# A graph layer with a routed expert layer: the dense stage in another order

### Which function is being tuned?

```python
def conv(h, W, b, src, dst):                       # mean of the neighbours' projected rows
    msgs = (h @ W.T + b)[src]
    return segment_sum(msgs, dst) / maximum(segment_sum(ones, dst), 1)[:, None]

h = layernorm(x)
inputs = concat([conv(h, W_in, b_in, src, dst), conv(h, W_out, b_out, dst, src)])
i_r, i_i, i_n = split(inputs @ W_ih.T + b_ih, 3)
h_r, h_i, h_n = split(h @ W_hh.T + b_hh, 3)
new = tanh(i_n + sigmoid(i_r + h_r) * h_n)
z = sigmoid(i_i + h_i)
x1 = x + (1 - z) * h + z * new
f = layernorm(x1)
p = softmax(relu(f @ router_w1 + router_b1) @ router_w2 + router_b2)      # 6 experts
w, which = top_k(p, 2); w = softmax(w)
out = x1 + sum over the two: w * (relu(relu(f @ w1[e] + b1[e]) @ w2[e] + b2[e]) @ w3[e] + b3[e])
```

### Which lines change?

Everything is in the dense stage.

- ScalarE instead of VectorE makes the normalised rows `h`, and beside them `xh = x + h`, so that VectorE's last step on a tile is one instruction and not two. Loads of tile t are issued when tile t-2 has been turned, and not when its new rows are done.
- The key that the one-hots are compared with is made one bucket ahead; the bucket bounds are read into registers once and kept.
- VectorE makes the one-hots of the next bucket before the new rows of this tile, and the low half of the next tile's a part in the middle of them, ahead of the routing.
- TensorE runs the next bucket sum between the router's first product and its scores; the list products of a pair come a pair later, so a third list follows the loop.
- Routing has 13 linked steps for 17 (two tiles in one instruction where there were two). ScalarE's stores of a pair move from the end of the pass to the beginning of the next.
- The steps of the mean's flags, of tile b and of the places are regrouped.

The diff, cut to its core:

```diff
             def load_tile(r, o):
-                jj = o % 2
-                act.wait_ge(S["x_used"], r * 2 + (o + 1))
-                for t_, src_ in ((x_t, x_tiles), (mean_a_t, means_tiles)):
-                    act.dma_start(t_[:, jj, :], src_[bass.ds(r * 2 + o, 1), :, :].rearrange("a p d -> (a p) d")
+                jj, t_ = o % 2, r * 2 + o
+                if not (isinstance(r, int) and o < 2):
+                    act.wait_ge(S["tile_a_turned"], t_ - 1)
+                    act.wait_ge(S["h_tile_ready"], t_ - 1)
+                    act.sem_inc(S["turn"], 1)
+                for tile, src_ in ((x_t, x_tiles), (mean_a_t, means_tiles)):
+                    act.dma_start(tile[:, jj, :], src_[bass.ds(t_, 1), :, :].rearrange("a p d -> (a p) d")
                                   ).then_inc(x_landed[jj], 16)
 
+            def node_rows(r, o):
+                jj, t_ = o % 2, r * 2 + o
+                act.wait_ge(x_landed[jj], r * 32 + (o // 2 * 32 + 32))
+                act.sem_inc(S["turn"], 1)
+                act.wait_ge(S["x_used"], t_ + 1)
+                act.sem_inc(S["turn"], 1)
+                a.activation(h_t[:, jj, :], x_t[:, jj, :], ACT.Identity, scale=rstd[:, bass.ds(t_, 1)],
+                             bias=mean_scaled[:, bass.ds(t_, 1)])
+                a.activation(xh_t[:, jj, :], x_t[:, jj, :], ACT.Identity, scale=rstd_plus[:, bass.ds(t_, 1)],
+                             bias=mean_scaled[:, bass.ds(t_, 1)]).then_inc(S["h_tile_ready"], 1)
 
...
             def scores(q):
-                for tt in range(2):
-                    act.wait_ge(S["shifted_ready"], q * 2 + (tt + 1))
-                    a.activation(prob[:, tt, 0:NE], logits[:, tt, :], ACT.Exp, bias=rt[:, 2 + tt:3 + tt],
-                                 accum_out=rt[:, 4 + tt:5 + tt]).then_inc(S["exp_ready"], 1)
+                act.wait_ge(S["shifted_ready"], q + 1)
+                a.activation(prob[:, :, 0:NE], logits[:], ACT.Exp).then_inc(S["exp_ready"], 1)
                 act.wait_ge(S["prob_gap_ready"], q + 1)
                 a.activation(rt[:, 10:12], rt[:, 8:10], ACT.Exp).then_inc(S["gap_exp_ready"], 1)
 
...
+            def pair_body(q, first=False):
                 out_mean(q, 2)
+                if not first:
+                    store_routed(q - 1)
+                store_x1(q)
+                node_rows(q, 3)
+                load_tile(q, 4)
                 rz_values(q, 2)
+                tile_a(q, 3)
                 turned_pair(q)
+                routing(q)
                 new_values(q, 2)
-                tile_a(q, 3)
-                load_tile(q, 4)
-                routing(q)
+                node_rows(q, 4)
+                load_tile(q, 5)
                 out_mean(q, 3)
                 rz_values(q, 3)
                 tile_a(q, 4)
+                new_values(q, 3)
                 scores(q)
-                store_routed(q)
-                new_values(q, 3)
-                load_tile(q, 5)
-                store_x1(q + 1)
+
+            pair_body(0, True)
+            with act.Fori(1, NB // 2 - 1) as q:
+                pair_body(q)
             last = NB // 2 - 1
+            store_routed(last - 1)
+            store_x1(last)
...
-            def node_rows(r, o):
-
-                jj, j = o % 2, r * 2 + o
-                v.wait_ge(x_landed[jj], r * 32 + (o // 2 * 32 + 32))
-                e.tensor_scalar(h_t[:, jj, :], x_t[:, jj, :], moments[:, bass.ds(j, 1), 0], rstd[:, bass.ds(j, 1)],
-                                ALU.subtract, ALU.mult).then_inc(S["h_tile_ready"], 1)
+            def scale_rows():
+                e.scalar_tensor_tensor(out=mean_scaled, in0=moments[:, :, 0], scalar=-1.0, in1=rstd[:],
+                                       op0=ALU.mult, op1=ALU.mult)
+                e.tensor_scalar(rstd_plus, rstd[:], 1.0, None, ALU.add).then_inc(S["rows_scaled"], 1)
 
...
             def out_means(r, o):
 
-                bucket_mean(1, r * 2 + o, 0, mean_b[:])
-                e.tensor_copy(flags[:, 0:2], has_edge[:, :, bass.ds(r * 2 + o, 1)].rearrange("p a b -> p (a b)")
-                              ).then_inc(S["flags_ready"], 1)
+                j = r * 2 + o
+                v.wait_ge(S["bucket_done"], j + (NB + 1))
+                e.tensor_scalar(inv_count[:, 0:1], counts[0][:, 0:1], 1.0, None, ALU.max).then_inc(S["inv_step"], 1)
+                e.tensor_scalar(flags[:, 1:2], counts[0][:, 0:1], 1.0, None, ALU.min)
+                v.wait_ge(S["inv_step"], j * 2 + (2 * NB + 1))
+                e.reciprocal(inv_count[:, 1:2], inv_count[:, 0:1]).then_inc(S["inv_ready"], 1)
+                e.tensor_copy(flags[:, 0:1], has_edge[:, bass.ds(j, 1)]).then_inc(S["flags_ready"], 1)
+                v.wait_ge(S["inv_ready"], j + (NB + 1))
+                e.tensor_scalar(inv_count[:, 2:3], inv_count[:, 1:2], 1.0 / LO_SCALE, None, ALU.mult
+                                ).then_inc(S["inv_step"], 1)
+                v.wait_ge(S["inv_step"], j * 2 + (2 * NB + 2))
+                v.wait_ge(S["hi_mean_ready"], j + (NB + 1))
+                e.scalar_tensor_tensor(out=mean_b[:], in0=sums[0][:, D:2 * D], scalar=inv_count[:, 2:3],
+                                       in1=hi_mean[:], op0=ALU.mult, op1=ALU.add).then_inc(S["evac_done"], 1)
 
...
+                if between is not None:
+                    tile_a_low(r, between)
                 v.wait_ge(S["new_ready"], j1)
                 next_(e.tensor_tensor(new_t, new_t, h_t[:, jj, :], ALU.subtract))
                 next_(e.scalar_tensor_tensor(out=new_t, in0=gates[:, D:2 * D], scalar=1.0, in1=new_t,
                                              op0=ALU.add, op1=ALU.mult))
                 v.wait_ge(S["out_landed"], r * 16 + (o // 2 * 16 + 16))
                 v.sem_inc(S["turn"], 1)
-                next_(e.scalar_tensor_tensor(out=x1[:, jj, :], in0=new_t, scalar=0.5, in1=x_t[:, jj, :],
-                                             op0=ALU.mult, op1=ALU.add))
-                next_(e.tensor_tensor(x1[:, jj, :], x1[:, jj, :], h_t[:, jj, :], ALU.add))
+                e.scalar_tensor_tensor(out=x1[:, jj, :], in0=new_t, scalar=0.5, in1=xh_t[:, jj, :],
+                                       op0=ALU.mult, op1=ALU.add).then_inc(S["x_used"], 1)
                 assert n["gate_step"] == GATE_STEPS
-                v.sem_inc(S["x_used"], 1)
+
+            def row_stats(q):
+
+                n["norm_step"] = 0
+                v.wait_ge(S["x_used"], q * 2 + (CREDIT + 2))
+                n["norm_step"] += 1
+                for jj in range(2):
+                    ins = e.bn_stats(ln_pair[:, jj, :], x1[:, jj, :])
+                ins.then_inc(S["norm_step"], 1)
 
...
                 next_(e.tensor_tensor(logits[:], two(route_bank[:, LOGITS:LOGITS + 2 * NE]), r_b2[:], ALU.add))
                 next_(e.tensor_reduce(rt[:, 0:2], logits[:], AX_X, ALU.max))
-                next_(e.tensor_scalar(rt[:, 2:4], rt[:, 0:2], -1.0, None, ALU.mult))
-                v.sem_inc(S["shifted_ready"], 2)
-                v.wait_ge(S["exp_ready"], q * 2 + 2)
+                e.tensor_tensor(logits[:], logits[:], per_tile(rt[:, 0:2]).to_broadcast([P, 2, NE]), ALU.subtract
+                                ).then_inc(S["shifted_ready"], 1)
+                v.wait_ge(S["exp_ready"], q + 1)
+                next_(e.tensor_reduce(rt[:, 4:6], prob[:, :, 0:NE], AX_X, ALU.add))
                 next_(e.reciprocal(rt[:, 6:8], rt[:, 4:6]))
+                next_(e.tensor_tensor(prob[:, :, 0:NE], prob[:, :, 0:NE],
+                                      per_tile(rt[:, 6:8]).to_broadcast([P, 2, NE]), ALU.mult))
+                v.sem_inc(S["turn"], 1)
...
+            def bucket_batches(j, count):
+                v.sem_inc(S["turn"], 1)
+                return [v.value_load(first_batch[0:1, 1, bass.ds(j + i, 1)], min_val=0, max_val=BATCHES - 1)
+                        for i in range(count)]
+
+            def next_key(j, k):
+                e.tensor_scalar(node_key[:, k, :], iota_cols[:, 0:P], bucket_key[:, bass.ds(j, 1)], None, ALU.add
+                                ).then_inc(S["key_ready"], 1)
+
+            def node_onehots(j, k, lo, hi):
+
+                v.wait_ge(S["key_ready"], j + (NB + 1))
+                v.sem_inc(S["turn"], 1)
+
+                def visit(b):
+                    at_ = b + j
+                    v.wait_ge(S["node_onehot_used"], at_ + (VISITS + 1))
+                    v.sem_inc(S["turn"], 1)
+                    e.tensor_tensor(
+                        onehot_node[:, bass.ds((at_ + VISITS) % OH, 1), :, :].rearrange("p a s m -> p (a s) m"),
+                        receiver[1][:, bass.ds(b * BATCH, BATCH)].rearrange("p (s o) -> p s o", o=1
+                                                                            ).to_broadcast([P, BATCH, P]),
+                        node_key[:, k:k + 1, :].to_broadcast([P, BATCH, P]),
+                        ALU.is_equal).then_inc(S["node_onehot_ready"], 1)
+
+                visit(lo)
```

(180 more changed lines are left out.)

10 lines of the change are left out of this document (2 added, 8 removed).

### Where does the old version spend its time?

How to read it: one execution, slowest core, us unless ns; L and a number is a source line. 1 busy time by engine, 2 the same in 40 slices (tenths; PEclk the granted TensorE clock), 3 DMA queues, 4 the chain that set the end, 5 groups by cost and what they waited for, 6 DMA issues and landing times. The chain is left out here.

```text
span 3471.0 us, 66551 instructions
## 1 busy us (share of the span) xinstructions
PE 2571.2 (74%) x14268; PEld 1553.6 (45%) x14269; DVE 2247.3 (65%) x7408; ACT 807.0 (23%) x1297; POOL 2302.0 (66%) x2221
## 2 busy tenths in 40 slices
PE   5550699578878777778757778777877787669896
PEld 2220355234434334344434545454545454457775
DVE  5888899567777777777746666666666666632221
ACT  0002577322223222222201111111111111134443
POOL 2277777677777777777757666666666656047775
PEclk9895899799999999999978888888888888779998
DMA  2003100153333333333333333333333333024443
GB/s 72 0 0 91 46 1 0 24 154 104 104 104 106 103 102 104 100 106 104 103 90 118 113 100 105 106 114 100 104 111 114 100 100 107 25 60 77 78 80 54
DMA packets 167881, 293.76 MB, mean 85 GB/s; under 512 B 46611, under 2 KB 112916, under 8 KB 167830
## 3 DMA queue, kind: packets, MB, share of 16 engines
q0 software_dynamic: 109056, 235.68, 25.9%
q10 hardware_dynamic: 38566, 36.42, 3.2%
q1 hardware_dynamic: 20208, 21.15, 2.0%
HBM read 250.60 MB, written 42.49 MB: 84 GB/s over the span
## 5 line engine op out<-in xcount | busy, mean ns | idle before, releaser
L403 POOL DMA_INDIRECT over<-split_rows,gather_row x784 | 767.4, 979 | 421.4 <-issue 229.3
L403 POOL DMA_INDIRECT ring<-split_rows,live x784 | 814.9, 1039 | 250.7 <-issue 232.1
L1411 PE MATMUL bank<-live,live 128*128 128x393 f16 x4728 | 868.9, 337 | 111.9 <-DVE live L902 111.9
L1411 PEld LDWEIGHTS bank<-live,live 128*128 128x128 f16 x4728 | 446.6, 99 | 462.5 <-DVE live L902 115.7
L371 POOL DMA_INDIRECT list<-sort,sort x384 | 397.2, 1034 | 252.4 <-issue 127.2
L898 DVE TENSOR_SCALAR live<-iota_cols,live,live 128x128 f16<-128x128 f16 x1564 | 420.6, 327 | 85.3 <-PE bank L1411 82.0
L1474 PE MATMUL bank<-ring,dense 128*128 x980 | 279.5, 387 | 213.5 <-SPq L498 123.3
L560 ACT ACTIVATE live<-live,live 128x788 f16<-128x788 f16 x245 | 233.1, 952 | 771.4 <-PE bank L1411 728.6
L1474 PE MATMUL bank<-over,dense 128*128 x980 | 315.3, 433 | 93.1 <-issue 55.4
L1475 PE MATMUL bank<-ones_col,dense 128*128 128x1 f16 x1960 | 336.1, 171 | 0.0
L1514 PE MATMUL bank<-dense,dense 128*128 128x512 f32 (+1 forms) x600 | 236.8, 395 | 95.1 <-DVE dense L1069 95.1
(11 more groups left out here) (289 smaller groups left out, 3671.9 us busy)
## 6 DMA issues: line engine op xcount, KB each, us to landing
ring<-split_rows,live POOLq DMA_INDIRECT x784
over<-split_rows,gather_row POOLq DMA_INDIRECT x784, 2.7
dense<-in_x ACTq DMA_DIRECT2D x52, 128.0 KB, 2.1
dense<-in_edge_means ACTq DMA_DIRECT2D x52, 128.0 KB, 2.3
routed_rows<-dense ACTq DMA_DIRECT2D x25, 264.0 KB, 2.3
norm<-in_x SPq DMA_DIRECT2D x10, 640.0 KB, 5.6
split_rows<-norm SPq DMA_DIRECT2D x10, 640.0 KB, 4.1
in_edge_means<-dense ACTq DMA_DIRECT2D x50, 128.0 KB
```

The source lines that it names most:

```text
L403: g.indirect_dma_start(out=rings[d][:, i % ring_slots[d], :], out_offset=None, in_=table[:], in_offset=bass.IndirectOffsetOnAxis(ap=gather ...
L1411: ins = t.matmul(bank[h][:, 0:HS + 1], row_payload[:, k, half * P:half * P + P], slot_step[:, k, h * HS:h * HS + HS + 1], start=False, sto ...
```

### How fast was the old version?

| | |
|---|---|
| time, median of 3 runs | 3473.74 us (3472.68 to 3474.76) |
| the profiled execution | 3472.76 us, span 3471.0 us |
| TensorE (PE) busy | 2571.2 us, 74% |
| VectorE (DVE) busy | 2247.3 us, 65% |
| GpSimd (POOL) busy | 2302.0 us, 66% |
| ScalarE (ACT) busy | 807.0 us, 23% |
| granted TensorE clock, mean | 0.885 |
| 2200 to 2400 us, in the dense stage | PE busy 153.5, DVE 127.5, POOL 124.9, ACT 23.7 us; clock 0.86 |

### What was expected?

The loop TensorE - VectorE - ScalarE, 48.8 us a pair, was taken to bound the dense stage until the gathers do. 24 x (6.9 - 1) = 142, less 5, gives 137 us, plus 15 us from the clock: 3320 us, range 3282 to 3385.

### Faster or slower?

The kernel now needs 5.7% less time.

The changed kernel takes 3276.83 us (median of 8 runs, 3272.37 to 3281.52) beside 3474.22 us for the kernel before (median of 8 runs on the same chip). The ratio is 0.9432, 95% interval 0.9422 to 0.9442: some 197 us less. The profiled execution has a span of 3272.5 us, 198.5 us less than the 3471.0 us of before.

A forecast was written before the change was run, and what follows sets the result against it.

The forecast's parts named there:

- two waits of TensorE: Dense stage: the gate products' 4.1 us for tile a's low half and the scores' 2.8 us for Relu go, 6.9 us a pair.
- The loop of the other engines bounds the kernel before: Dense stage: it runs at the pace of the loop TensorE - VectorE - ScalarE, 48.8 us a pair of tiles.
- the gathers bound what can be gained: Dense stage: shortening the loop helps until GpSimd's gathers bound it, their work and issue being 39.9 us a pair.
- The floor: Dense stage: the gathers' limit lies GpSimd's 192 us of waiting for free slots below the time before, at about 3282 us.
- VectorE must keep up: Dense stage: VectorE has 2.5 us a pair of wait to give and loses 1.7 of scaling and addition, plus four routing links.
- What else moves only costs: Dense stage: list one-hots ahead of the odd tile's mean and ScalarE's issues ahead of the gates cost 1 us a pair.
- A higher clock: Whole kernel: fewer idle stretches should raise the clock, by estimate worth 15 us.
- A third list behind the loop: Behind the dense stage's loop: the added third list costs 5 us.

### Why was the prediction wrong, and where it was right?

The main cause of the measured 197 us: the loop of TensorE, VectorE and ScalarE fell from 49.6 us a pass to less than the gathers need, so that GpSimd gathers without a stop. Its wait for free slots in the ring went from 192.1 to 2.7 us. That the gathers bound the stage now is shown: with 188 of the 784 gathers left out the changed kernel took 3198.45 us, 78 us less, and a pass 37.7 us instead of 41.5; the kernel before, with the same gathers left out, took 3460.88 us for 3476.2, and GpSimd waited 414.0 us instead. What shortened the loop is either half of the change: the work taken off VectorE alone brought 3298.2 us, the new order of steps alone 3281.7 us.

The forecast was 3320 us, 3282 at the least, by two waits of TensorE that the change would remove; 3276.83 us were measured. Its direction was right, but the reason given for the size was not, so that it came within 45 us was luck.

- *The loop of the other engines bounds the kernel before, and the gathers bound what can be gained.* Right, by the runs just told.
- *The floor lies 192 us below the time before, at about 3282 us.* This is the step by which the range failed: the time was 5 us below its lower end. I took the whole of GpSimd's wait as the most that could go, and the end of the stage as fixed. From first to last gather 172.5 us went, since work and issue became 16.9 us longer. But the last bucket sum now ends 18.2 us behind the last gather, where it had been 43.6: 25.4 us more. About half of that (19.1 to 5.7 us) is that TensorE stands closer behind the last gather, the other half (24.5 to 12.4 us) that the steps between the last two bucket sums became shorter.
- *Two waits of TensorE are what the change takes away, 5.9 us a pair net: 4.1 us for the low half of the next tile's a part, which stood behind the routing, and 2.8 us for the router's scores, less 1 us given back.* Wrong as a mechanism, and this was the main term of the sum. The two moves that remove these waits, made alone on the kernel before, took 3481.9 us for 3476.2: the waits went, and TensorE waited 78.2 us for one-hots and 74.7 us for the mean instead, in 800 us. Undone in the changed kernel, they left it at 3279.0 us. With fewer gathers they showed their own worth, 1.4 us a pass (39.1 for 37.7). The step that failed is to take a wait for what would be saved without it. The low half was late because everything ahead of it on VectorE was late; moving it ahead of the routing made the routing, and the mean behind it, late instead.
- *VectorE must keep up; it loses the row scaling, one addition and four routing links.* The forecast set this against new work and gave it no gain of its own. With the work taken off VectorE alone (rows by ScalarE, one addition, four links, and with them the freer loads), in the old order, the kernel took 3298.2 us, and a pass 42.2 us; TensorE's wait for the low half fell from 66.6 to 6.2 us in 800 us although the low half was not moved.
- *What else moves only costs: 1 us a pair is given back for the list one-hots ahead of the odd tile's mean and for ScalarE's issues ahead of the gates.* The rest of the new order gained instead: the whole order alone, with VectorE's work as it was, took 3281.7 us, where the two moves by themselves had brought nothing. The two halves do not add, since the gathers cut off what goes beyond 8.1 us a pass (49.6 to 41.5); with fewer gathers the loop of the change ran at 37.7.
- *A higher clock gives 15 us.* No row stood behind this term, and no run shows it by itself. In 2000 to 2600 us TensorE was busy 463.3 us before and 497.3 us after, that is 38.3 and 34.4 us in a pass for the same products: 3.9 us a pass, some 94 us of TensorE's time in 24 passes. How much of it lies on the path is open: with the two moves alone the clock rose from 0.86 to 0.90 between 2000 and 2400 us and the pass stayed at 49.7 us.
- *A third list behind the loop costs 5 us.* Not seen as a loss: from the last bucket sum to the first gather of the expert stage it was 57.7 us before and 57.6 after, all changes behind the loop together.

Left open: which piece of the new order does most (key and bounds made early, one-hots ahead of the new values, or the lists' place), and likewise within the work taken off, where the freed loads are one of the pieces. No run takes these apart.

GpSimd itself is held by a gather. The Trainium skill, "DMA: Bandwidth & Descriptors", section "SWDGE vs HWDGE vs iDMA", says that for transfers issued from GpSimd the engine's own software computes the descriptors. The trace is in keeping with that: in both kernels a gather of 128 rows mostly held GpSimd for 0.95 us, and where slots were free the next began 0.30 us later. What it does in that time the trace does not show.

### What carries over to other kernels?

A wait in the view of waits tells who was late, not what is gained by moving the late step: add up the whole pass of the engine that was late, and see what then becomes late in its place. Where a source runs ahead through a ring, its own work and issue time is the floor from its first transfer to its last; leave out a part of its transfers to see what the loop behind it could do. And count the rest behind the last transfer as a term of its own: here it was 43.6 us with the old loop and 18.2 with the new one, and 35.4 where the loop was only just level with the gathers.

### What did the runs show of the hardware?

The granted clock of TensorE rose with the change. Between 2200 and 2400 us, from the view by stretches (columns as above), the kernel before:

```profile
2200.00:2400.00 200.00, 153.51 (x837) 97.71 (x838) 127.50 (x439) 23.66 (x60) 124.92 (x128) 0.86 0.35 105
```

and the changed kernel:

```profile
2200.00:2400.00 200.00, 163.26 (x975) 106.62 (x973) 129.25 (x487) 36.35 (x76) 152.82 (x155) 0.94 0.42 128
```

More products were done at a clock of 0.94 for 0.86; in the changed kernel with fewer gathers, where TensorE waited 11.5 us for rows in 800 (49.9 with all of them), it was 1.00. How long TensorE waits does not settle it: with the two moves alone it waited 158.6 us for VectorE and ScalarE, more than the 124.8 us of before, and was granted 0.90.

A mean of 0.86 is made of stretches at two levels, 1.2 and 2.4 GHz. In the kernel before the 512-column products of one bucket sum, run one behind another, changed from the lower to the higher in the middle:

```profile
2304.85 0.59 PE L1474 MATMUL bank<-over,dense 128*128 x1
...
2305.31 0.58 PE L1474 MATMUL bank<-over,dense 128*128 x1
...
2305.75 0.38 PE L1474 MATMUL bank<-over,dense 128*128 x1
...
2305.99 0.38 PE L1474 MATMUL bank<-over,dense 128*128 x1
```

A product took 0.59 us and the next began 0.46 us behind it, then 0.38 and 0.24 us. The Trainium skill, "TensorE: Matmul & The Clock Gate", section "Part 1: The HAM clock gate", says that the slower level is the default and that activity releases it; here too the rise came while products ran without a wait.
